# Graph convolution, linear attention and mixture of experts: pair 0's convolution gets buffers of its own beside pair 1's, and the first and last turns are written out

## What was changed

Pair 0's convolution gets a set of buffers of its own (`rooms[0]`), laid into `shared`, and its signals get semaphores of their own; all later pairs use `rooms[1]`. So the steps of pairs 0 and 1 can be interleaved. The opening is written out with the pair before each name: the convolutions of pairs 0 and 1 together, then attention of pair 0 with the convolution of pair 2, then attention of pair 1 with the rest of pair 2's convolution and the feed-forward steps of pair 0. The body serves turns 2 to 6, in a slightly other order, and the closing is written out too. The raw weights are loaded into the place where their low halves are written afterwards, all without waits, with the routed experts' columns last, and their splits are spread over steps of pairs 0 and 1. The input of pair 1 is loaded near the start, and the constants come in two parts, of which the first product waits for the first alone. A pair without a prefix in the diff is that of the turn.

```diff
 class Signal:
 
 
-    def __init__(self, sem, names):
-        self.sem, self.names = sem, names
-        self.turn = 0
+    def __init__(self, sem, names, first=None):
+        self.sem, self.names, self.first = sem, names, first
+        self.turns = {}
+
+    def of(self, pair):
+
+        return self.first if self.first is not None and not pair else self.sem
 
     def at(self, pair, name):
 
-        return pair * len(self.names) + self.names.index(name) + 1
-
...
 CHAINS["ffn"] = ffn_steps()
-FIRST = {"conv": "gn", "tail": "xb", "attn": "tok0", "route": "tk0", "ffn": "gu0"}
-AHEAD = {"conv": 1, "tail": 1, "attn": 0, "route": 0, "ffn": -1}
+FIRST = {"conv": "gn", "tail": "xb", "attn": "tok0", "route": "tk0"}
+AHEAD = {"conv": 1, "tail": 1, "attn": 0, "route": 0}
+TURNS = (2, PAIRS - 2)
 
 OPENING = """
-    gn xg xT0 tok0 tok1 nrm M xT1 r4 Y0 xl0 xl1 prod Epre Eexp k0 k1 lg silu v1 Erep q0 v0 kt r3 q1 xb lr dent kv p2
-    rd S00 sp0 rv0 V00 cb S01 sp1 st0 rv1 at0 V01 S10 Y1 V10 st1 r1 o0 o1 S11 tc0 V11 tc1 at1 z1 r2 wo0 wo1 tk0 tk1 z2
-    nrm2 z3 xn0 exp xn1
+    0:gn 0:xg 0:xT0 1:gn 1:xg 0:M 1:xT0 0:xT1 1:M 1:xT1 0:Y0 0:prod 0:Epre 1:Y0 0:Eexp 0:Erep 0:lr 1:prod 0:p2 1:Epre
+    0:sp0 1:Eexp 0:rv0 0:sp1 1:Erep 0:st0 1:lr 0:rv1 0:Y1 1:p2 0:st1 0:o0 1:sp0 1:rv0 1:sp1 0:o1 1:st0 0:xb 1:rv1
+    0:tc0 0:tc1 0:z1 1:xb 0:z2 1:Y1 0:z3 1:st1 1:o0 1:o1 1:tc0 0:tok0 1:tc1 1:z1 2:gn 0:tok1 2:xg 0:nrm 2:xT0 1:z2
+    0:xl0 0:xl1 2:M 1:z3 0:k0 2:xT1 2:Y0 0:k1 0:v1 0:q0 0:v0 0:kt 0:q1 2:prod 0:dent 0:kv 2:Epre 2:Eexp 0:rd 0:S00
+    2:Erep 2:lr 0:V00 0:S01 2:p2 0:at0 0:V01 0:S10 2:sp0 0:V10 0:S11 2:rv0 2:sp1 0:V11 0:at1 2:st0 0:wo0 2:rv1 0:wo1
+    2:Y1 0:tk0 0:tk1 0:nrm2 2:st1 2:o0 0:xn0 0:xn1 1:tok0 1:tok1 1:nrm +1 0:lg 0:r1 +1 2:o1 0:r2 1:xl0 1:xl1 2:xb +2
+    0:r3 +1 0:silu 0:r4 1:k0 1:k1 +2 1:v1 1:q0 0:cb +4 1:v0 +2 0:exp 1:kt 1:q1 +1 2:tc0 +1 1:dent +1 1:kv +3 1:rd +2
+    1:S00 +1 2:tc1 1:V00 +1 1:S01 +1 1:at0 1:V01 +1 1:S10 +5 2:z1 +1 1:V10 +1 1:S11 +2 1:V11 +2 1:at1 2:z2 1:wo0 1:wo1
+    +4 1:tk0 1:tk1 +4 1:nrm2 +1 2:z3 +1 1:xn0 1:xn1 1:exp +1
 """
 
 BODY = """
-    +1 tok0 +1 gn tok1 +1 lg r1 +1 nrm xg r2 +1 xT0 M xl0 xl1 +1 r3 xT1 +1 Y0 k0 k1 +1 v1 q0 v0 kt +1 q1 prod silu +1
-    r4 +1 Epre dent cb kv +1 rd +1 Eexp +1 S00 +1 Erep +1 lr +2 p2 +2 sp0 +2 rv0 sp1 +1 st0 V00 +2 rv1 +1 S01 +2 Y1 +2
-    st1 +3 xb o0 o1 at0 V01 S10 +1 tc0 tc1 V10 z1 +1 S11 +2 V11 at1 +2 z2 wo0 +1 wo1 +3 tk0 tk1 +4 nrm2 z3 +2 xn0 xn1
-    +1 exp
+    +1 tok0 tok1 lg +1 gn nrm +1 r1 +1 xg xT0 r2 +1 M +1 xl0 xl1 xT1 +1 r3 +1 Y0 k0 k1 v1 q0 v0 kt +1 q1 prod silu r4
+    +2 Epre dent cb kv +1 rd +2 Eexp S00 +1 Erep +1 lr +2 p2 +2 sp0 +2 rv0 sp1 +1 st0 V00 +2 rv1 +1 Y1 +2 st1 o0 +2
+    S01 +1 at0 +1 o1 +1 V01 S10 +1 tc0 xb +1 tc1 V10 z1 S11 +2 V11 +3 at1 z2 +1 wo0 wo1 +2 tk0 tk1 +5 nrm2 z3 +1 xn0
+    xn1 +1 exp
 """
 
 CLOSING = """
-    +1 gn o0 tok0 tok1 nrm +2 xT0 st1 lg r1 xl0 xl1 +1 r2 +1 r3 k0 Y1 +1 k1 silu xb z1 v1 +1 rv0 r4 lr +1 q0 z2 v0 kt
-    q1 +3 xg Epre cb sp0 dent kv +1 p2 Erep +2 rd +3 tc0 +1 o1 S00 +1 st0 +2 V00 +1 S01 +1 at0 V01 +1 Eexp Y0 +2 S10
-    +3 sp1 prod V10 +2 S11 +1 rv1 V11 +2 at1 +3 wo0 +1 xT1 +2 wo1 tc1 +3 tk0 tk1 +2 M +1 nrm2 +2 z3 +1 xn0 xn1 exp +1
+    +1 7:tok0 7:tok1 6:lg +1 7:nrm +1 6:r1 +2 7:xl0 7:xl1 +2 6:r2 +1 6:r3 7:k0 7:k1 7:v1 7:q0 7:v0 7:kt 7:q1 6:silu +2
+    6:r4 +1 7:dent 6:cb 7:kv +1 7:rd +2 7:S00 +3 7:V00 +1 7:S01 +4 7:at0 7:V01 7:S10 +3 7:V10 +1 7:S11 +1 7:V11 +5
+    7:at1 +3 7:wo0 +4 7:wo1 +4 7:tk0 7:tk1 +5 7:nrm2 +1 7:xn0 7:xn1 7:exp +2 7:lg +1 7:r1 +2 7:r2 +1 7:r3 +1 7:silu +1
+    7:r4 +4 7:cb +42
...
 def program():
 
     out = []
-    for turn in range(-1, PAIRS + 2):
-        flat = body(OPENING if turn < 1 else BODY if turn < PAIRS - 1 else CLOSING)
+    steps = [(p, n) for p in range(PAIRS) for n in ffn_steps()]
+
+    def put(pair, name):
+        if name[0] == "+":
+            n = int(name[1:])
+            out.extend(steps[:n])
+            del steps[:n]
+        else:
+            out.append((pair, name))
+
+    for word in OPENING.split():
+        put(int(word.split(":")[0]) if ":" in word else None, word.split(":")[-1])
+    flat = BODY.split()
+    for turn in range(TURNS[0], TURNS[1] + 1):
         for i, name in enumerate(flat):
-            c = chain_of(name)
-            pair = turn + AHEAD[c] - (FIRST[c] in flat and i < flat.index(FIRST[c]))
-            if 0 <= pair < PAIRS:
-                out.append((pair, name))
+            put(None if name[0] == "+" else turn + AHEAD[chain_of(name)] - (i < flat.index(FIRST[chain_of(name)])), name)
+    for word in CLOSING.split():
+        put(int(word.split(":")[0]) if ":" in word else None, word.split(":")[-1])
...
+        with ExitStack() as loading:
+            raw = loading.enter_context(nc.sbuf_tensor("raw_weights", [P, 2 * 768 + 4 * FF + CHUNKS * N], F32))[:, :]
+
+        wqkv_l = sb("wqkv_l", [P, 2, 768], F32R)
+        gate_l = sb("gate_l", [P, 2, FF], F32R)
+        up_l = sb("up_l", [P, 2, FF], F32R)
+        down_l = sb("down_l", [P, CHUNKS, N], F32R)
...
+        rooms = [conv_room(shared[:, 0:3072], shared[:, 3072:6144], shared[:, 6144:7168], shared[:, 7168:7680], shared[:, 2816:3008]),
+                 conv_room(*(sb(n, [P, w])[:, :] for n, w in (("first", 3072), ("filters", 3072), ("x_s", 1024), ("conv_small", 424), ("row_sums", 192))))]
+
+        def room(p):
+
+            return rooms[min(p, 1)]
...
-        PIECES = []
+        PIECES = [(spread_rows, spread[0:32, :, :], None, kept[0:32, 2].rearrange("p c b l -> p (c b l)").rearrange("p (j m) -> p j m", m=P))]
         for c in range(2):
-            PIECES.append((wqkvT[c * P:(c + 1) * P, :], wqkv_h[:, c, :], wqkv_l[:, c, :]))
-        for w, high, low in ((gateT, gate_h, gate_l), (upT, up_h, up_l)):
-            for k in range(2):
-                for part in (slice(0, wide), slice(wide, 2 * wide)):
-                    PIECES.append((w[k * P:(k + 1) * P, part], high[:, k, part], low[:, k, part]))
-        for k in range(4):
+            PIECES.append((wqkvT[c * P:(c + 1) * P, :], wqkv_h[:, c, :], wqkv_l[:, c, :], raw[:, wide * c:wide * (c + 1)]))
+        for part in (slice(wide, 2 * wide), slice(0, wide)):
+            for w, high, low, at in ((gateT, gate_h, gate_l, 2 * wide), (upT, up_h, up_l, 6 * wide)):
+                for k in range(2):
+                    PIECES.append((w[k * P:(k + 1) * P, part], high[:, k, part], low[:, k, part], raw[:, at + k * FF + part.start:at + k * FF + part.stop]))
+        for k in (2, 3, 0, 1):
             third = slice(3 * k, 3 * k + 3)
-            PIECES.append((down[3 * k * P:(3 * k + 3) * P, :].rearrange("(c j) n -> j c n", j=P), down_h[:, third, :], down_l[:, third, :]))
-        PIECES.append((spread_rows, spread[0:32, :, :], None))
-        HIGH_AT = {"xT1": 2, "Epre": 3, "p2": 3, "rv1": 1, "Y1": 3, "o0": 3}
-        LOW_AT = {"Erep": 3, "p2": 3, "st1": 8}
+            PIECES.append((down[3 * k * P:(3 * k + 3) * P, :].rearrange("(c j) n -> j c n", j=P), down_h[:, third, :], down_l[:, third, :],
+                           raw[:, wide * (10 + k):wide * (11 + k)].rearrange("p (c n) -> p c n", c=3)))
+
...
+        HIGH_AT = {"0:xT1": 2, "0:Epre": 2, "0:p2": 2, "1:Epre": 2, "0:rv1": 1, "0:Y1": 2, "1:Y1": 2, "1:o0": 2}
+        LOW_AT = {"0:Erep": 2, "0:p2": 2, "1:p2": 2, "0:st1": 2, "1:st1": 6}
 
         def splits(p, name, at):
 
-            if p or name not in at:
+            here = f"{p}:{name}"
+            if here not in at:
                 return []
-            order = in_order("conv", {n: n for n in at})
-            before = sum(at[n] for n in order[:order.index(name)])
-            return range(before, before + at[name])
-
-        def piece(i):
-
-            if i == len(PIECES) - 1:
-                a = SLOT * (i % SLOTS)
-                return shared[0:32, a:a + 1024].rearrange("p (j m) -> p j m", m=P)
-            v = shared[:, SLOT * (i % SLOTS):SLOT * (i % SLOTS) + wide]
-            return v.rearrange("p (c n) -> p c n", c=3) if i >= 10 else v
-
-        PREP_POOL = 11
+            order = [w for w in (f"{q}:{n}" for q, n in PROGRAM) if w in at]
+            before = sum(at[n] for n in order[:order.index(here)])
+            return range(before, before + at[here])
+
+        PREP_POOL = 12
         assert len(PIECES) == sum(HIGH_AT.values()) == sum(LOW_AT.values()) + 1
         block = ctx.enter_context(nc.Block())
 
         @block.sync
         def _(sp):
             for b in range(2):
-                sp.dma_start(x_s[:, b], x_v[0, b]).then_inc(x_loaded, 16)
-            sp.dma_start(cs[:, :], consts).then_inc(load["small"], 16)
+                sp.dma_start(rooms[0].x_s[:, b], x_v[0, b]).then_inc(first_x_loaded, 16)
+            sp.dma_start(cs[:, 0:256], consts[:, 0:256]).then_inc(load["first"], 16)
             sp.dma_start(sm[:, :], small).then_inc(load["small"], 16)
+            sp.dma_start(cs[:, 256:], consts[:, 256:]).then_inc(load["rest"], 16)
+            for b in range(2):
```

(156 more changed lines are left out.)

553 lines of the change are left out of this document (270 added, 283 removed), and 2 rows, old and new, of tables (conv_act, conv_dve).

## The program it belongs to

```python
def conv(x, ...):                         # x [16, 256, 16, 16] after _gn
    lhs = einsum('bnft,n->btf', x, U1) @ U2
    rhs = einsum('f,bnft->bnt', U3, x)
    E = softmax(einsum('kj,bij->bik', V_e, sigmoid(lhs @ rhs + b_e)))
    x_tat = einsum('bnfj,bjt->bnft', x, E)
    lhs2 = einsum('bnft,t->bnf', x_tat, W1) @ W2
    rhs2 = einsum('f,bnft->btn', W3, x_tat)
    S = softmax(einsum('kj,bij->bik', V_s, sigmoid(lhs2 @ rhs2 + b_s)))
    for k in range(3):
        r = einsum('mn,bmn,bmft->bnft', cheb[k], S, x)
        out += einsum('bnft,fo->bnot', r, Theta[k])
    tc = conv_1x3_along_t(relu(out), tw) + tb
    y = relu(einsum('bnft,of->bnot', x, rw) + rb + tc)
    return layer_norm_over_t(y) * gamma + beta

x = x + conv(_gn(x), ...)
t = tokens(x)                             # 256 tokens of 256 channels for each sample
t = t + linear_attention(_ln_t(t))        # 16 heads, elu + 1, running sums over tokens, then Wo and bo
t = t + moe(_ln_t(t))                     # shared expert of 512, and 4 of 16 experts of 64, chosen by group
```

## The kernel as it stood

| | before |
|---|---|
| median of 3 runs | 1072.17 us (1068.46 to 1080.69) |
| the profiled execution | 1067.88 us, span 1066.1 us |
| TensorE busy | 958.8 us (90%) |
| VectorE busy | 616.8 us (58%) |
| ScalarE busy | 429.0 us (40%) |
| GpSimd busy | 210.6 us (20%) |
| mean granted clock of TensorE | 0.941 |
| read from HBM, written | 12.38 MB, 4.19 MB |
| TensorE's share of the chain that ended last | 77% |

### Its profile

The page is one execution under the profiler, slowest core; times in us unless marked ns, Lnnn a source line. Parts: engine busy times, 40 slices in busy tenths (PEclk is TensorE's granted clock), DMA queues, the critical chain, the costliest instruction groups (busy, mean ns, idle before and its releaser), DMA issues.

```text
span 1066.1 us, 20148 instructions
## 1 busy us (share of the span) xinstructions
PE 958.8 (90%) x8240; PEld 858.4 (81%) x8240; DVE 616.8 (58%) x1662; ACT 429.0 (40%) x810; POOL 210.6 (20%) x183
## 2 busy tenths in 40 slices
PE   3737785999999999999989999999989999999898
PEld 2536564989888988988888988988888898988897
DVE  4486536753777447753777447753767447644422
ACT  3513411653246513652246513652246423631322
POOL 1020002011230123011230123011221114011222
PEclk9686896899999999999999999999989999899899
DMA  6210000000100000000100000000000000000000
GB/s 219 89 40 1 1 21 1 1 2 1 31 11 1 1 31 2 11 1 1 32 10 2 1 31 2 11 1 3 29 11 1 2 11 2 10 2 11 10 8 14
DMA packets 14235, 17.87 MB, mean 17 GB/s; under 512 B 1056, under 2 KB 12576, under 8 KB 14144
## 3 DMA queue, kind: packets, MB, share of 16 engines
q1 hardware_dynamic: 14144, 16.58, 4.8%
HBM read 12.38 MB, written 4.19 MB: 16 GB/s over the span
## 4 chain that ended last, share of the span: by engine, by line
PE 77%; ACT 6%; DVE 3%; issue 1%; POOL 1%; POOLq 0%; DVEq 0%; ACTq 0%
PE ring L1294 7%; PE g_ps L493 5%; PE d_ps L493 5%; PE u_ps L493 4%; PE d_ps L495 4%; PE u_ps L494 4%; PE d_ps L494 4%; PE g_ps L495 4%; PE g_ps L494 4%; PE u_ps L495 4%; PE ring L1172 3%; PE num L1200 3%; PE ring L493 3%; PE ring L1405 3%; PE ring L1277 2%; PE ring L494 2%
## 5 line engine op out<-in xcount | busy, mean ns | idle before, releaser
L645 POOL TENSOR_TENSOR hl<-hb,hh 128x512 fp32r<-128x512 f32 x96 | 127.5, 1328 | 551.1 <-ACT hh L787 551.1
L493 PE MATMUL d_ps<-hh,down_h 128*128 128x256 f32 x384 | 115.1, 300 | 19.1 <-POOL hl L645 19.1
L493 PE MATMUL g_ps<-xf_h,gate_h 128*128 128x256 f32 x352 | 111.3, 316 | 0.4 <-DVE hb L1147 0.3
L787 ACT ACTIVATE hh<-hb 128x512 fp32r<-128x512 f32 x96 | 60.4, 629 | 124.5 <-DVE hb L1147 112.6
L495 PE MATMUL d_ps<-hh,down_l 128*128 128x256 f32 x384 | 108.4, 282 | 0.0
L494 PE MATMUL d_ps<-hl,down_h 128*128 128x256 f32 x384 | 108.2, 282 | 0.0
L493 PE MATMUL u_ps<-xf_h,up_h 128*128 128x256 f32 x352 | 101.1, 287 | 0.0
L494 PE MATMUL u_ps<-xf_l,up_h 128*128 128x256 f32 x352 | 101.0, 287 | 0.0
L495 PE MATMUL g_ps<-xf_h,gate_l 128*128 128x256 f32 x352 | 101.0, 287 | 0.0
L495 PE MATMUL u_ps<-xf_h,up_l 128*128 128x256 f32 x352 | 100.8, 286 | 0.0
L494 PE MATMUL g_ps<-xf_l,gate_h 128*128 128x256 f32 x352 | 100.8, 286 | 0.0
(11 more groups left out here) (253 smaller groups left out, 2284.7 us busy)
## 6 DMA issues: line engine op xcount, KB each, us to landing
x_s<-in_x SPq DMA_DIRECT2D x16, 256.0 KB, 2.8
out_x<-kept SPq DMA_DIRECT2D x16, 256.0 KB, 2.2
shared<-in_gateT SPq DMA_DIRECT2D x4, 384.0 KB, 8.3
shared<-in_upT SPq DMA_DIRECT2D x4, 384.0 KB, 3.8
shared<-in_down SPq DMA_DIRECT2D x4, 384.0 KB, 4.1
cheb_s<-in_cheb SPq DMA_DIRECT2D x3, 256.0 KB, 5.2
shared<-in_wqkvT SPq DMA_DIRECT2D x2, 384.0 KB, 6.8
constants<-in_consts SPq DMA_DIRECT2D x1, 417.0 KB, 4.7
```

The source lines that it names most:

```text
L493: eng.matmul(ps, wh, xh, start=start, stop=False, **how)
L645: pool.tensor_tensor(hl[:, j % 2, :], hb, hh[:, j % 2, :].bitcast(F32), ALU.subtract).then_inc(*ffn_pool.mark(f"lo{j}"))
L787: act.activation(hh[:, j % 2, :], hb, ACT.Copy).then_inc(*ffn_act.mark(f"hi{j}"))
```

## On the chip

Change in run time: -5.0%.

| | before | after |
|---|---|---|
| median | 1071.76 us (1068.46 to 1080.69) | 1016.88 us (1016.5 to 1023.4) |
| the profiled execution's span | 1066.1 us | 1015.1 us |
| TensorE busy | 958.8 us (90%) | 945.5 us (93%) |
| mean granted clock of TensorE | 0.941 | 0.966 |

The ratio is 0.950, with an interval of 0.9436 to 0.9564: 5% faster, twice the forecast gain. The same 8240 products are made in 13 us less of busy time, so part of the gain is clock. Where a ratio or a range further down does not match its medians, a disturbed run has been left out of it.

The account below looks back on a forecast made before the run. The prediction took TensorE's work as the bound from the page's eighth slice on and a chain of latencies before it; 1072 - 12 (opening) - 18 (convolution moved out) + 2 (thinner turn 1) = 1044 us, range 1026 to 1062 us.

Parts of the forecast that it names:

- The opening shrinks by 12 us: Up to the first feed-forward step: two convolutions together about 90 us, attention 0 85 us, so 175 us instead of 187.
- Turn 1 loses 18 us of convolution: Turn 1, bound by TensorE, no longer does some 18 us of pair 2's convolution, which moves into the opening.
- The further 2 us that I took back: In turn 1: 2 us of the gain taken back because the turn is thinner, with less work.
- The closing order and the weights' loads count as nothing: In the closing and the weights' loads: the changed order and loading were given no effect on the time.
- busy nine tenths or more: From the profile page's eighth slice on, TensorE is this busy, so time there is TensorE's work in its own order.
- The strongest way to the other side: Opening: in-order queues let pair 1 delay pair 0's chain, turn 1 starves; 187 + 35 us, 1090 us total; slower by over 1%: 0.03.

## Looking back

### Why the prediction was right in direction and half the size

**The main cause of the measured outcome is two changes of nearly equal worth, of which only the first was priced.** With the new buffers, loads and opening and the old order behind them the kernel took 1050.2 us against 1072.8, 22.6 us less. With the old opening and only the new order behind it, it took 1046.6 us against 1071.0, 24.4 us less. Both together took 1016.9 us, 55 us less. The traces, each of one execution, show where most of the 8 us lies that the two do not add up to. Up to the first half of pair 1's feed-forward output (out0) the changed kernel is 25.8 us ahead. Behind that point the new order takes 670 us, with the new opening as with the old (670.0 and 669.3). The old order takes 695.2 us behind the old opening, but 704.6 us behind the new one, with the same products and a lower clock (two body turns at 0.96 in place of one, and 0.93 in place of 0.95 in the closing's second stage). Why the clock fell more often there is open.

**"The opening shrinks by 12 us": the right way, but too large.** The time up to the first feed-forward product went from 187.0 to 179.4 us, 7.6 us less, with pair 2's convolution in it; I had 175. And 5.1 us of that are pair 0's router logits, which stood in front of that point before, at half clock, and stand behind it now. With them set aside the opening shrank by 2.5 us. The parts had the forecast lengths: attention 0's first product came at 91.7 us (the two convolutions were to take 90), and attention 0 with its filler took 88 us (85 forecast). The work taken in was right too: without the logits TensorE's busy time up to there rose from 111 to 130 us, by 19 (18 forecast).

**"Turn 1 loses 18 us of convolution": right.** The two stages behind the opening lost 2.6 + 15.6 = 18.2 us. With the logits set aside it is 20.9 us, of which 17 are TensorE's work and 3.9 idle time; 2.4 of these are a wait that the new order took away, so the close match of 18.2 is in part luck. With pair 2's convolution put back into turn 1 the kernel took 1031.7 us, 15 us more, and the traces show why: with the logits set aside the convolution costs 14 us in the opening, where TensorE has gaps, and 23 us where TensorE is the bound. The further 2 us that I took back for a turn 1 starved of work did not show; that turn was idle for 2.3 us of 104. All that was priced, 12 + 18 - 2 = 28 us, measured 25.8.

**"The closing order and the weights' loads count as nothing": this step failed.** The order behind the opening brought 25 us by the stages of the two traces, 8.7 in four body turns and 16.8 in the closing. I had read "busy nine tenths or more" as "bound by TensorE's work" and so took the order there as free. The reading of the page was loose as well: four slices behind the seventh show an eight, and the clock is below nine tenths in five of the first seven slices, not four, and in four more behind them. And the page of the kernel before already had the row that says otherwise: TensorE idle for 19.1 us in front of the down products, released by GpSimd. Eight waits of 2.0 to 2.8 us stood where the last hidden step is followed by at most one set of transposes before its down step, so that ScalarE's copies and table load, its high half and GpSimd's 1.29 us lay bare. The changed order puts the router's logits and a second set of transposes there. What the loads of the weights brought is not shown apart: the first product started 6.75 us into the span in place of 8.22, and no run changed the loads alone.

**What one step's place is worth.** With the logits alone put back behind the down step, the changed kernel took 1044.6 us (1042.5 by its ratio) and its span grew by 25.4 us, from 1015.1 to 1040.5. Of these 4.3 us came ahead of the first moved step, at a lower clock, and 21.1 us behind it. The seven gaps account for about 16 us, the wait at the down step rising from 1.9 to 17.9; the rest is time at half clock, of which there was some 10 us more (24 against 14 behind 204 us of the traces). The same step moved alone in the kernel before gave 17 us by the medians and 13.5 by the spans: the wait at the down step fell from 19.1 to 2.9 us, but the transposes of a convolution's input then waited 10.5 us for VectorE, in seven places, where they had waited 4.9 us in two. So the logits are the larger part of what the order is worth in the changed kernel (33 us, 1050.2 to 1016.9), and they need the steps around them arranged too.

**The strongest way to the other side did not happen.** It said that pair 1 would hold up every link of pair 0's chain and that the opening would grow to 222 us. With the pairs interleaved and pair 2's convolution left out, the opening took 170.9 us, 16 less than before with the same products, although attention 0 did start later, at 92.7 us in place of 83.4.

### What to carry to other kernels

A kernel whose profile says nine tenths busy is not yet free of order: take the largest row of idle time of the bounding engine, find the step it stands in front of, and look for work of another chain that is ready by then to put in the gap. Where a chain of latencies opens the kernel, filler work is cheaper there than later, here 14 us against 23, but not free. And when a change rewrites an order by the way, price that order from the waits of the bounding engine in each stage, not from the change's title.

### What the runs showed of the hardware

I had not expected that gaps as short as these would be followed by half clock. In the kernel before, TensorE waited 2.40 us in front of the down product at 782.45 us, and 1 us later began a spell at a granted clock of 0.50, 1.2 of 2.4 GHz, in which it was busy throughout and yet made 51 products, against 95 in the next stretch of the same length:

```profile
783.50:793.70 10.20, 10.20 (x51) 10.20 (x50) 5.06 (x23) 1.14 (x4) 2.02 (x2) 0.50 0.08 26
793.70:803.90 10.20, 9.53 (x95) 8.84 (x95) 8.67 (x48) 6.84 (x14) 1.30 (x1) 1.00 0.01 2
```

The Trainium skill, "TensorE: Matmul & The Clock Gate", Part 1, has a table of two states with clocks of 1.2 and 2.4 GHz, and the windows show these two levels. In the changed kernel with the logits put back, a gap of 1.95 us that ended at 398.92 us had the same behind it:

```profile
399.90:410.10 10.20, 10.20 (x50) 10.20 (x50) 4.38 (x22) 2.15 (x5) 1.10 (x2) 0.50 0.08 26
```

Gaps of the same length in two later turns of the same run, ended at 645.69 and 765.65 us, were followed by no low spell, and those turns were 3.8 us shorter. Nor does a low spell need a gap. In four body turns of the kernel before a shorter one began 5 to 6 us after the gap, less than 1 us behind the last logits product in the turn looked at (427.8 and 428.5 us), and the changed kernel, which has no such gap, still has one in three of its four body turns. Here TensorE was busy without a pause with 8 transposes and the 24 logits products of 16 columns, and the clock fell during the last of these:

```profile
507.60:510.90 3.30, 3.30 (x33) 3.30 (x32) 3.22 (x14) 1.64 (x3) 1.45 (x2) 1.00 0.00 0
510.90:514.30 3.40, 3.40 (x18) 3.40 (x17) 1.74 (x11) 0.23 (x1) 0.83 (x1) 0.50 0.02 5
```

The clock is also a part of what makes one kernel's time vary from execution to execution: with the logits put back it took 1037.5 to 1046.9 us, at mean clocks of 0.962 and 0.949, and the changed kernel 1016.5 to 1023.4, at 0.965 and 0.957. Why the clock falls behind one gap and not behind its twin is open; no run here tells.
